# A two-layer GNN kernel: the layer norm of layer 0 moved in between the edge work, with smaller root products and a first pair in two halves

## The chip, the cores and the metric

One NeuronCore of a Trainium2 chip runs the whole program. The metric is the device time of one execution in microseconds, and the median of the runs is compared. The engines are TensorE (PE; PEld is its weight load), VectorE (DVE), ScalarE (ACT), GpSimd (POOL) and SyncE (SP). Each runs its own instructions in order, and they wait for one another on semaphores. A "q" behind a name (SPq, ACTq) is the engine's own sequencer, which issues DMAs.

## The reference, cut to what matters

The graph has 100,000 nodes with 16 features and 50,000 edges sorted by destination. Both layers are of the form `x = x + layer(relu(layernorm(x)))`. Layer 0, the one that is changed:

```
src, dst = edge_index
h   = silu(edge_attr @ W1 + b1)                 # [E, 64]
We  = (h @ W2 + b2).reshape(-1, 16, 16)         # a 16x16 matrix for each edge
msg = einsum('ei,eio->eo', x[src], We)
aggr = segment_sum(msg, dst) / maximum(segment_sum(1, dst), 1)
out = aggr + x @ root + bias
out = layernorm(out, ln_w, ln_b)
return silu(out + x)
```

Here `x` is already `relu(layernorm(x))`. Layer 1 computes an attention over the edges of each destination; nothing in it is changed.

## The kernel before

The edges are padded to 392 tiles of 128, one edge for each SBUF partition. A **chunk** is 8 tiles (`CT`) with 16 rows of nodes for each partition (`NS`); there are 49 chunks, 0 to 48. Two chunks are a **pair**; `i, q, b` name chunk `4i + 2q + b`, so q counts the pair (g = 2i + q) and b the chunk in it (b = 0 is called even here, b = 1 odd). Pairs 0 and 1 are written out, pairs 2 to 21 run in a hardware loop of 10 iterations of two pairs, and pairs 22, 23 and the single chunk of pair 24 are written out again. After layer 0 a **node stage** adds the sums of the nodes up, and layer 1 follows.

Nothing schedules the work: the order on each engine is the order in which the code is written, and the semaphores do the rest. For one pair of layer 0:

- **SP** `load_pair` (L437 to 444) loads the source indices and the chunk's own rows of x of the pair that is two ahead, once the normalised rows `hx` of this pair are there (`l0_hx`). `load_edges` and `load_split` load edge features. `put` (L460 to 468) writes the 8 running sums of the chunk before to `agg_tab`, each to a row whose number SP first loads into a register (`value_load`, L466); `keep_msg` (L470 to 475) writes the messages. In a chunk the order is load_pair and load_split (even only), put 0 and 1, load_edges, put 2, keep_msg.
- **POOL** `gather` (L674 to 683) fetches the rows x[src] of the pair with 16 indirect DMAs, once `load_pair` has landed.
- **DVE** does the layer norm of the pair's 48 rows for each partition. `row_sums` and `rows_less_mean` (L1420 to 1431) stand in the odd chunk of the pair before. `rows_scaled` (L1343 to 1353) stands ahead of the even chunk: it sums the squares, takes the reciprocal root with `rstd` (L1225 to 1232: a guess from the bits, then three Newton steps of three instructions) and scales. The 11 small instructions depend on one another. Then come for each chunk four rounds of `products` (L1359) and `sums` (L1370), and between them the 8 steps of `running` (L1407), which add the sums of the chunk before, then `places`, `split` (L1415) and `spread` (L1390).
- **PE** makes the edge matrices (`weights`, L766, four rounds, in banks 0 and 1), places the messages of the chunk before (`place_msg`, L776), transposes the chunk's rows of hx (L804), computes the next chunk's `hidden` (L786), and the root product: two groups of a matmul of 256 columns (128 of root, 128 of the identity, L819) and one with a row of ones that adds bias (L820).
- **ACT** copies the transposed rows (L1037), applies silu (`hidden`, L997), makes the one-hot matrices (L1005, L1008), copies the root product to `rr` and the rows themselves, with ln_b added, to `hb` (both L1045), squares the next pair's rows (L1013, in the odd chunk) and casts edge features (L1023).

`tot0`, `v0`, `y0`, `t0` are the small tiles of the norm; `xin` holds the rows, `sq` their squares.

## Time and profile before

| | us |
|---|---|
| median of 3 runs | 2063.95 (2063.92 to 2067.76) |
| the profiled execution, its time | 2072.52 |
| the profiled execution, its span | 2070.4 |
| its mean granted TensorE clock | 0.929 of full speed |
| PE busy | 1619.2 (78% of the span) |
| DVE busy | 1759.0 (85%) |
| ACT busy | 1154.5 (56%) |
| POOL busy | 1214.9 (59%) |

The profiled execution takes 2.1 us more than its span and 8.6 us (0.4%) more than the median. In its span, layer 0 starts its loop at about 111 us and leaves it at about 658 us, the node stage runs to about 898 us, and layer 1 takes the rest. Times of rows are microseconds from the start of the span. The number behind an engine and a line is that line of the kernel, and `x8` counts instructions that a row merges.

### The profile page before, as it was taken

The numbers are of one execution on the slowest core, as the hardware profiler recorded it, in microseconds if no ns is written. First come the engines' busy times: TensorE is split into PE (matmuls) and PEld (weight loads), VectorE is DVE, ScalarE is ACT, GpSimd is POOL, SyncE is SP. The second block draws the span as 40 slices with busy tenths as digits, with TensorE's granted clock in tenths as the row PEclk, the third lists the DMA queues.
The fourth block names the chain that finished last, engine by engine and source line by source line (L and its number), as shares of the span: only waits on it lengthen the run. The fifth ranks groups of instructions, "written<-read, shape, count | busy, mean of one in ns | idle before, by whom it ended". The sixth has DMA issues, their size and how long they took to land.

```text
span 2070.4 us, 39049 instructions
## 1 busy us (share of the span) xinstructions
PE 1619.2 (78%) x7733; PEld 1194.6 (58%) x7733; DVE 1759.0 (85%) x3495; ACT 1154.5 (56%) x2603; POOL 1214.9 (59%) x1196
## 2 busy tenths in 40 slices
PE   2688888888888757539989898988989898898911
PEld 1455555555555455317777776777777677777711
DVE  5888888888888849849989999999999999999852
ACT  1434444444444455117767777777777777777720
POOL 6555565655556000044777777777777777777531
PEclk9889999999999978869999999999999999999955
DMA  6533333333333252542222222222222222222165
GB/s 197 178 75 72 75 76 78 72 75 77 75 77 74 61 144 64 141 118 55 74 62 56 80 56 81 57 69 68 60 78 57 81 57 74 64 61 78 33 157 156
DMA packets 287575, 173.11 MB, mean 84 GB/s; under 512 B 103618, under 2 KB 269406, under 8 KB 287384
## 3 DMA queue, kind: packets, MB, share of 16 engines
q1 hardware_dynamic: 230100, 143.95, 24.5%
q0 software_dynamic: 38240, 9.70, 4.9%
q10 hardware_dynamic: 19142, 18.56, 2.7%
q14 instruction: 76, 0.62, 0.1%
q8 instruction: 17, 0.28, 0.1%
HBM read 104.85 MB, written 68.07 MB: 84 GB/s over the span
## 4 chain that ended last, share of the span: by engine, by line
PE 28%; DVE 21%; DMA 15%; issue 13%; ACT 8%; SPq 8%; POOL 6%; ACTq 1%; DVEq 1%; POOLq 0%
DMA arena<-in_dst_dram 9%; PE psum L766 8%; PE psum L786 4%; PE psum L776 3%; ACT arena L1005 3%; POOL ft_tab L721 3%; SPq L591 2%; DMA out_dram<-arena 2%; POOL arena L711 2%; DVE arena L1675 2%; DVE arena L1700 2%; DVE arena L1722 2%; SPq L621 2%; DVE arena L1683 2%; PE psum L925 1%
## 5 line engine op out<-in xcount | busy, mean ns | idle before, releaser
L711 POOL DMA_INDIRECT arena<-x_tab,arena x392 | 380.5, 971 | 311.8 <-DMA arena<-in_src_cols_dram 193.4
L680 POOL DMA_INDIRECT arena<-in_x_dram,arena x392 | 391.9, 1000 | 277.8 <-DMA arena<-in_x_dram 154.3
L721 POOL DMA_INDIRECT ft_tab<-arena x392 | 425.5, 1086 | 132.2 <-issue 112.1
L1675 DVE TENSOR_TENSOR arena<-psum,arena 128x512 f32<-128x512 f32 x392 | 268.5, 686 | 28.3 <-PE psum L894 23.0
L936 PE MATMUL psum<-arena 128*128 128x256 f32 x784 | 236.0, 393 | 41.3 <-ACT arena L1159 41.1
L766 PE MATMUL psum<-w_sb,arena 128*128 128x256 f32 x784 | 230.5, 445 | 34.7 <-ACT arena L997 28.5
L1700 DVE TENSOR_TENSOR_SCAN arena<-arena,psum 128x256 f32<-128x256 f32 x392 | 246.6, 672 | 0.2 <-PE psum L917 0.2
L894 PE MATMUL psum<-wstack,arena 99*128 99x512 bf16 x392 | 151.5, 387 | 85.5 <-DMA arena<-in_dst_dram 76.7
L766 PEld LDWEIGHTS psum<-w_sb,arena 128*128 128x128 f32 x784 | 166.4, 224 | 86.3 <-ACT arena L997 30.1
L947 PE MATMUL psum<-arena 128*128 128x256 f32 x784 | 201.4, 379 | 2.3 <-DVE arena L1683 2.3
L925 PE MATMUL psum<-arena 128*128 128x256 f32 x784 | 202.1, 380 | 0.0
L936 PEld LDWEIGHTS psum<-arena 128*128 128x128 f32 x784 | 140.9, 190 | 96.2 <-ACT arena L1159 81.0
L939 PE MATMUL psum<-arena,ident_sb 128*128 128x256 f32 x588 | 174.9, 379 | 0.0
L1359 DVE TENSOR_TENSOR arena<-psum,arena 128x512 f32<-128x512 f32 x196 | 134.6, 687 | 44.3 <-PE psum L766 41.3
L1165 ACT ACTIVATE arena<-psum 128x512 f32<-128x512 f32 x196 | 117.0, 597 | 87.5 <-PE psum L925 86.1
L997 ACT ACTIVATE arena<-psum,b_sb 64x512 f32<-64x512 f32 x98 | 61.5, 676 | 186.9 <-PE psum L786 186.8
L947 PEld LDWEIGHTS psum<-arena 128*128 128x128 f32 x784 | 148.7, 190 | 23.3 <-DVE arena L1683 3.1
L1728 DVE TENSOR_REDUCE arena<-arena 128x32 f32<-128x512 f32 x196 | 133.6, 681 | 30.3 <-DMA ft_tab<-arena 29.3
L1190 ACT ACTIVATE arena<-psum 128x512 f32<-128x512 f32 x147 | 87.3, 594 | 121.7 <-DVE arena L1722 120.0
L1722 DVE TENSOR_TENSOR arena<-arena 128x512 f32<-128x512 f32 x196 | 134.4, 686 | 9.2 <-ACT arena L1167 8.5
L925 PEld LDWEIGHTS psum<-arena 128*128 128x128 f32 x784 | 134.0, 191 | 10.5 <-issue 0.3
L1407 DVE SCALAR_TENSOR_TENSOR arena<-arena,psum 128x136 f32<-128x136 f32 x391 | 136.4, 349 | 3.1 <-PE psum L776 1.4
(201 smaller groups left out, 3359.5 us busy)
## 6 DMA issues: line engine op xcount, KB each, us to landing
agg_tab<-arena SPq DMA_DIRECT2D x392, 68.0 KB
arena<-flag_tab SPq DMA_DIRECT2D x49, 512.0 KB
arena<-in_dst_dram SPq DMA_DIRECT2D x49, 512.0 KB
row_tab<-arena SPq DMA_DIRECT2D x784, 4.0 KB
agg_tab<-arena ACTq DMA_DIRECT2D x4, 1666.0 KB
arena<-agg_tab SPq DMA_DIRECT2D x8, 816.0 KB, 4.9
arena<-in_x_dram SPq DMA_DIRECT2D x50, 128.0 KB, 2.2
arena<-in_x_dram,arena POOLq DMA_INDIRECT x392
```

Source lines behind the costliest of these rows:

```text
L680: pool.indirect_dma_start(out=xin[q][:, b, t, :], out_offset=None, in_=x, in_offset=bass.IndirectOffsetOnAxis(ap=src0[q][:, b * CT + t:b * ...
L711: pool.indirect_dma_start(out=rows1[b][:, t, :], out_offset=None, in_=x1_tab, in_offset=bass.IndirectOffsetOnAxis(ap=src1[b][:, t:t + 1], ...
L721: pool.indirect_dma_start(out=ft_tab, out_offset=bass.IndirectOffsetOnAxis(ap=sc1[b][:, t:t + 1], axis=0), in_=fts[b][:, t, :], in_offset= ...
L766: ins = pe.matmul(bank[s % 2][0:P, k * W:(k + 1) * W], hid[b][:, t * P:(t + 1) * P], w2_sb[:, :], start=True, stop=True)
L894: pe.matmul(bank[t][0:P, :], stk[b][:, (2 * s + t) * P:(2 * s + t + 1) * P], wstack[:, :], start=True, stop=True).then_inc(l1_A, 1)
L925: ins = pe.matmul(bank[5][0:P, t * W:(t + 1) * W], Sm[b][:, 2 * s + t, :], ex[q][:, t, :], start=True, stop=True)
L936: ins = pe.matmul(bank[4][0:P, t * W:(t + 1) * W], Lm[b][:, 2 * s + t, :], MT[q][:, t, :], start=True, stop=alone)
L939: ins = pe.matmul(bank[4][0:P, t * W:(t + 1) * W], ident_sb[0:P, 0:P], En[(k - 2) % 8][:, t, 1, :], start=False, stop=True)
L947: ins = pe.matmul(bank[6 + q][0:P, t * W:(t + 1) * W], Sm[b][:, 2 * s + t, :], wv[q][:, t, :], start=True, stop=True)
L1675: V.tensor_tensor(En[k % 8][:, t, :, :].rearrange("p m (o i) -> p m o i", i=C), bank[t][0:P, :].rearrange("p (m o i) -> p m o i", m=2, i=C ...
L1700: ins = V.tensor_tensor_scan(Mx[q][:, h, :], flg[b][:, 2 * s * P:(2 * s + 2) * P], bank[2][:, h * 2 * P:(h + 1) * 2 * P], 0.0, ALU.min, AL ...
L1722: V.tensor_tensor(at, ex[q], Rd[q], ALU.mult).then_inc(l1_at, 1)
```

## The change

Edits, all in layer 0 unless said:

- **Layer norm between the work.** For every pair after the first two, `row_sums` and `rows_less_mean` of the next pair stand in the even chunk, ACT's squares are in the even chunk too, and the sum of squares, the root and the scaling stand one by one between the instructions of the odd chunk. The scaling, which gives `hx`, is thus done before the next pair begins.
- **Root by a polynomial.** After the guess, the ratio v·y·y is corrected by one polynomial of degree 3 in place of three Newton steps: 8 instructions, not 11 (also in the node stage, twice).
- **Root product of 128 columns.** The identity half is gone: ACT copies `hx` to `hb` directly. The bias row becomes three bf16 parts that sum to it, with a bf16 matmul of 3 rows. `ln_b` is now added in the node stage, by one more bf16 matmul for each of its PSUM banks.
- **First pair chunk by chunk.** The rows of chunk 0 are normalised when its 8 gathers have landed, those of chunk 1 later. `place_rows` and `pick_tiles` move behind chunk 0. The clearing of `agg_tab` moves from ACT's queue to SP's, behind the first centring.

```diff
@@ DVE @@
-            def rows_scaled(i, q):
+            def rows_scaled(i, q, after):
                 g = 2 * i + q
-                dve.wait_ge(l0_sq, g + 1)
-                link(V.tensor_reduce(tot0, sq, X, ALU.add))
-                rstd(y0, v0, t0, tot0)
+                dve.wait_ge(s_dve, after)
                 wait_pos(dve, l0_ht, 2 * (g - 1))
+                wait_pos(dve, l0_hb, 2 * (g - 1))
                 V.scalar_tensor_tensor(hx[q]..., xi, 0.0, wide(y0, 2 * R), ALU.max, ALU.mult
                                        ).then_inc(l0_hx, 1)
-                dve.wait_ge(l0_hx, g + 1)
...
+                def even():
...
+                    sums(i, q, b, 2)
+                    if ln:
+                        m = row_sums(*nxt)
+                    running(3)
+                    if ln:
+                        rows_less_mean(*nxt, m)
+                    products(i, q, b, 3)
...
+                def odd():
+                    products(i, q, b, 0)
+                    if ln:
+                        m = squares_sum(*nxt)
+                    sums(i, q, b, 0)
+                    if ln:
+                        m = variance(m)
+                    products(i, q, b, 1)
...
+                    split(i, q, 0)
+                    running(6)
+                    if ln:
+                        rows_scaled(*nxt, m)
+                    spread(i, q, b, here)
+                    running(7)
...
+            dve.wait_ge(first_got, 128)
+            dve.wait_ge(l0_x[0], loaded(0, 0))
+            half_centred(0, first_c)
+            tile_places()
+            dve.wait_ge(first_sq, 1)
+            half_scaled(0, first_hx)
+            chunk(0, 0, 0, ln=False)
+            place_rows()
+            dve.wait_ge(l0_got[0], gathered(0, 0))
+            half_centred(1, l0_c)
             pick_tiles()
-            chunk(0, 0, 0)
-            chunk(0, 0, 1)
+            dve.wait_ge(l0_sq, 1)
+            half_scaled(1, l0_hx)
+            chunk(0, 0, 1, ln=False)
+            rows_less_mean(0, 1, row_sums(0, 1))
             edge_setup()
...
+            rows_scaled(0, 1, ch.now())
             columns()
             chunk(0, 1, 0)
@@ PE @@
                 for g in range(2):
-                    pe.matmul(bank[5][:, g * 2 * LC:(g + 1) * 2 * LC], hT[:, g, :], root_sb[:, :], start=True, stop=False)
-                    ins = pe.matmul(bank[5][:, g * 2 * LC:(g + 1) * 2 * LC], ones_row[:, :], bias_row[:, :],
-                                    start=False, stop=True)
+                    at_ = bank[5][:, g * LC:(g + 1) * LC]
+                    pe.matmul(at_, hT[:, g, :], root_sb[:, :], start=True, stop=False)
+                    ins = pe.matmul(at_, ones_row[:, :], bias_all[:, 0:LC], start=False, stop=True)
@@ ACT @@
-                if b == 1:
-                    squares(g + 1, 1 - q)
                     cast(i, q, 1)
                 else:
+                    if not first and not last:
+                        squares(g + 1, 1 - q)
@@ SP @@
+            sp.wait_ge(s_zero, 1)
+            sp.wait_ge(first_c, 1)
+            clear(sp, agg_flat, s_zeroed)
```

What this does to the order of instructions is seen at two places.

**DVE, the start of pair 1 in layer 0** (the pairs of the loop have the same order). `arena` is the buffer that holds all of these tiles; 128x48 are the small tiles of the norm, 128x768 is the scaling, 128x512 are `products` and 128x136 `running`. Before:

```order
L1232 SCALAR_TENSOR_TENSOR arena<-arena 128x48 [waits s_dve]
L1230 SCALAR_TENSOR_TENSOR arena<-arena 128x48 [waits s_dve]
L1231 TENSOR_TENSOR arena<-arena 128x48 [waits s_dve]
L1232 SCALAR_TENSOR_TENSOR arena<-arena 128x48 [waits s_dve]
L1351 SCALAR_TENSOR_TENSOR arena<-arena 128x768 [waits s_dve]
L1359 TENSOR_TENSOR arena<-psum,arena 128x512 [waits l0_w,l0_hx]
L1370 TENSOR_REDUCE arena<-arena 128x32 [waits l0_kept_even,l0_prod]
L1359 TENSOR_TENSOR arena<-psum,arena 128x512 [waits l0_w]
L1407 SCALAR_TENSOR_TENSOR arena<-arena,psum 128x136 [waits l0_acc,l0_A]
```

The odd chunk of that pair in the change, whose norm is the next pair's:

```order
L1464 TENSOR_TENSOR arena<-psum,arena 128x512 [waits l0_w,l0_hx]
L1424 TENSOR_REDUCE arena<-arena 128x48 [waits l0_sq]
L1475 TENSOR_REDUCE arena<-arena 128x32 [waits l0_kept_odd,l0_prod]
L1267 TENSOR_SCALAR arena<-arena 128x48 [waits s_dve]
L1464 TENSOR_TENSOR arena<-psum,arena 128x512 [waits l0_w]
L1270 TENSOR_SCALAR arena<-arena 128x48 [waits s_dve]
L1512 SCALAR_TENSOR_TENSOR arena<-arena,psum 128x136 [waits l0_acc,l0_A,l0_put_even]
L1475 TENSOR_REDUCE arena<-arena 128x32 [waits l0_prod]
L1273 TENSOR_TENSOR arena<-arena 128x48 [waits s_dve]
```

The row of dependent small instructions ahead of the products is gone, and each of them now stands between two instructions that don't depend on it.

**SP, the start of the program**, between the last of the first loads and the first `put`. Before:

```order
L458 DMA arena<-in_ea16T_dram 128x256
L441 DMA arena<-in_src_cols_dram 128x16 [waits l0_hx,s_zeroed,s_row]
L443 DMA arena<-in_x_dram 128x2x128 x2
L451 DMA arena<-in_ea8T_dram 8x1024 [waits l0_z]
L474 DMA msg_tab<-arena 128x8x16 [waits l0_msg]
L466 TENSOR_LOAD arena [waits l0_acc]
```

In the change:

```order
L488 DMA arena<-in_ea16T_dram 128x256
L440 DMA agg_tab<-arena 128x7x476 [waits first_c,s_zero]
L440 DMA agg_tab<-arena 128x7x476 x3
L562 DMA msg_tab<-arena 128x16
L470 DMA arena<-in_src_cols_dram 128x16 [waits l0_hx]
L473 DMA arena<-in_x_dram 128x2x128 x2
L481 DMA arena<-in_ea8T_dram 8x1024 [waits l0_z]
L504 DMA msg_tab<-arena 128x8x16 [waits l0_msg]
L496 TENSOR_LOAD arena [waits l0_acc,s_zeroed,s_row]
```

Five stores that ACT issued now stand in SP's queue, and the wait for the cleared table (`s_zeroed`) has moved from the load of pair 2 to the first `put`. In SP's loop nothing is added, removed or moved.

## Rows read from the trace of the kernel before

**Rows 1.** Stretch, length, busy us: PE, PEld, DVE, ACT, POOL; PEclk, DMA share, GB/s.

```profile
107.30:653.90 546.60, 456.62 (x1854) 286.61 (x1854) 470.80 (x1061) 255.78 (x640) 318.24 (x319) 0.94 0.34 75
412.70:416.90 4.20, 3.95 (x11) 2.68 (x12) 3.95 (x9) 0.38 (x1) 0.00 (x0) 0.59 0.59 129
```

**Rows 2.** Chain of waits over one pair: start us, us, what.

```profile
389.60 1.86 PE psum L786 x4
...
393.18 0.63 PE psum L819 x2
...
400.10 1.86 PE psum L786 x4
...
408.06 0.96 DVE arena L1348
```

**Rows 3.** Timeline of DVE in the same pair: start us, us, instruction.

```profile
387.58 0.35 DVE L1407 SCALAR_TENSOR_TENSOR arena<-arena,psum 128x136 f32<-128x136 f32 x1
```

**Rows 4.** SP's waits in the loop, 111.5 to 657.6 us: total, times, longest.

```profile
SPq L466 <- DVE arena L1407: 17.9, 11, 1.8
SPq L441 <- DVE arena L1351: 5.6, 2, 4.7
```

**Rows 5.** Timeline of SP over two pairs of the loop.

```profile
387.65 0.36 SPq L441 DMA_DIRECT2D arena<-in_src_cols_dram  x1
...
391.19 6.33 SPq L467 DMA_DIRECT2D agg_tab<-arena  x6
...
412.38 0.38 SPq L474 DMA_DIRECT2D msg_tab<-arena  x1
412.98 0.41 SPq L441 DMA_DIRECT2D arena<-in_src_cols_dram  x1
...
438.94 0.38 SPq L474 DMA_DIRECT2D msg_tab<-arena  x1
442.25 0.36 SPq L441 DMA_DIRECT2D arena<-in_src_cols_dram  x1
```

**Rows 6.** Timeline of POOL: first and last of the 16 gathers of one pair.

```profile
391.75 0.94 POOL L680 DMA_INDIRECT arena<-in_x_dram,arena  x1 [8.94 <-DMA arena<-in_x_dram]
...
411.70 0.95 POOL L680 DMA_INDIRECT arena<-in_x_dram,arena  x1 [0.30 <-issue]
```

**Rows 7.** Chain of waits: a plain load, the eighth gather, a last gather's landing.

```profile
3.32 2.59 DMA arena<-in_x_dram
...
15.81 0.94 POOL arena L680
...
920.13 3.65 DMA arena<-x_tab,arena
```

**Rows 8.** As rows 1: chunk 1, and chunks 2 and 3.

```profile
53.30:64.80 11.50, 11.07 (x50) 6.99 (x49) 10.59 (x22) 7.05 (x18) 8.75 (x10) 1.00 0.18 36
79.50:111.60 32.10, 26.07 (x94) 16.53 (x95) 27.66 (x66) 12.79 (x32) 15.73 (x16) 0.81 0.67 198
```

**Rows 9.** Timeline of SP and ACT's queue: clearing, loop entered and left, last messages.

```profile
15.87 9.55 ACTq L985 DMA_DIRECT2D agg_tab<-arena  x4
...
111.64 0.38 SPq L441 DMA_DIRECT2D arena<-in_src_cols_dram  x1
...
658.45 0.36 SPq L441 DMA_DIRECT2D arena<-in_src_cols_dram  x1
...
725.78 0.43 SPq L474 DMA_DIRECT2D msg_tab<-arena  x1
```

**Rows 10.** SP's waits at the start (to 111.5 us).

```profile
SPq L439 <- DVE arena L1351: 28.6, 1, 28.6
```

**Rows 11.** SP's waits behind the loop (657.6 to 760 us).

```profile
SPq L466 <- DVE arena L1407: 15.8, 6, 6.2
```

**Rows 12.** Timeline of DVE: one step of the root in the node stage.

```profile
791.70 0.56 DVE L1231 TENSOR_TENSOR arena<-arena 128x384 f32<-128x384 f32 x1
```

**Rows 13.** The page's groups: a bf16 matmul of 512 columns.

```profile
L894 PE MATMUL psum<-wstack,arena 99*128 99x512 bf16 x392 | 151.5, 387 | 85.5 <-DMA arena<-in_dst_dram 76.7
```

More of the change, by code:

```diff
@@ L428, in split_cols, with loaded, gathered @@
             return SPLITC if not (isinstance(i, int) and 2 * i + q == PAIRS - 1) else SPLITC // 2
+        def loaded(i, q):
+            return 48 * i + 16 * chunks_of(i, q) + 16 * q
+        def gathered(i, q):
+            return 256 * i + 128 * chunks_of(i, q) - 128 * (1 - q)
         def chunks_of(i, q):
@@ L675, in gather @@
                 n = chunks_of(i, q)
-                pool.wait_ge(l0_x[q], 48 * i + 16 + 16 * n)
+                first = isinstance(i, int) and i == 0 and q == 0
+                if first:
+                    pool.wait_ge(first_src, 16)
+                else:
+                    pool.wait_ge(l0_x[q], loaded(i, q))
                 pool.sem_inc(l0_gate, 1)
@@ new lines, in chunk, with half_centred @@
+                if not first:
+                    dve.wait_ge(l0_hx, 2 * i + q + 1)
+                if b == 0:
+                    even()
+                else:
+                    odd()
+            def half_centred(k, done):
+                n = slice(k * R, (k + 1) * R)
+                link(V.tensor_reduce(tot0[:, n], xin[0][:, k, :, :], X, ALU.add))
+                V.scalar_tensor_tensor(xin[0][:, k, :, :], wide(tot0[:, n], R), -1.0 / C, xin[0][:, k, :, :],
+                                       ALU.mult, ALU.add).then_inc(done, 1)
@@ L1506, in _ @@
             for c in range(4 * (PAIRS // 2 - 1), NCH):
-                chunk(c // 4, c // 2 % 2, c % 2)
+                chunk(c // 4, c // 2 % 2, c % 2, ln=c < NCH - 1)
             for t in range(CT):
```

258 lines of the change are left out of this document (177 added, 81 removed).

## The prediction

> **What bounds the kernel now.** I read the busy time by stretch first [rows 1]. The loop of layer 0 takes 546.6 us for 20 pairs, 27.33 us each. DVE is busy for 470.8 us of it, 23.5 us a pair, and PE for 456.6 us, 22.8 us a pair, at a mean granted clock of 0.94. No engine is full, so something is serial. The chain of waits [rows 2] shows it: from one `hidden` product (389.60) to the next (400.10) PE and ACT hand work to each other for 10.5 us, and on the step from the odd to the even chunk comes the layer norm on DVE, from 408.06 to 412.70, 4.6 us in which PE has little to do. PE's clock is then granted at 0.59 in the next 4.2 us [rows 1], a mix of its two levels, 1.2 and 2.4 GHz. By this reading alone the change takes the norm off the path and leaves 2 x 10.5 = 21.0 us for PE and ACT, 22.2 us with ACT's other work, or what DVE needs: 23.5 less 3 root steps of 0.24 us, that is 22.8 us.
>
> The third reading is the one on which my number rests: what SP does. SP waits in the loop for only 17.9 us in 11 waits, and for 5.6 us more in two waits that belong to the first iteration [rows 4]. All the rest is its own issuing. Six puts take 6.33 us, and after the last message store of the iteration's second pair (438.94) the next load comes 3.3 us later (442.25), where between the two pairs of an iteration it is 0.6 us (412.38 to 412.98) [rows 5]. So the way round the loop costs SP some 2.7 us. From 387.65 to 442.25 an iteration takes 54.6 us and holds one wait of about 1.6 us (17.9 / 11). SP's own work is thus 53.0 us an iteration, **26.5 us a pair**, 0.8 us below the pair's time now. Counted over the whole loop it is (546.1 - 17.9 - 5.6) / 20 = 26.1 us, the lower end. The change leaves SP's loop as it is.
>
> **The start.** The eighth gather is issued at 15.81 us [rows 7] and lands 2.6 to 3.7 us later, as a plain load (2.59) and an undisturbed last gather (3.65) do [rows 7]. DVE then has the bias parts to make, some 12 small instructions (about 3.5 us from 15.8 on), centres half the rows (1 us), makes the tile places (2.7 us) and takes root and scaling of half the rows (3 us): the first product stands at about 26 us. Chunk 1 is what counts. Its rows come when the sixteenth gather has landed, which now takes 7 us beside the clearing and lands at 33.5. Chunk 0 and `place_rows` (6 + 3.3 us) fill DVE to 35.5, then come the centring, `pick_tiles` (4.4 us) and root and scaling, with ACT's squares between, so chunk 1 starts at about 45.4, where it now starts at 53.3 [rows 8]. It takes 11.5 us [rows 8], and 14.7 us lie between it and chunk 2 at 79.5; three root steps fewer and an earlier first half of the norm bring chunk 2 to about 70.2. Chunks 2 and 3 take 32.1 us at a clock of 0.81 [rows 8]; with the next norm inside them I take 27.3. The loop is entered at 97.5 and not at 111.6 [rows 9]: **-14.3 us**, with -8 (the 32.1 us stay at worst and a little is lost besides) and -17 as ends. In the first iteration SP waits for other work before and after, so that I book nothing.
>
> The clearing moves behind `first_c` into SP's queue. The four stores take 9.55 us to issue on ACT [rows 9]. SP waits 28.6 us at this place for the first pair [rows 10], so they are covered: its first put is due only in chunk 1, behind 45 us, and needs the table cleared by then. If it isn't, SP is late by what is missing, a few us.
>
> The Trainium skill, "Perfetto Trace Analysis", section "DMA Optimizations", says that where descriptor generation is the bottleneck, DMAs may be balanced across the engines that can issue them. That speaks against giving ACT's stores to SP, the engine that I take for the bound: by it the start would lose up to 9.6 us more. The wait of 28.6 us [rows 10] speaks for no loss.
>
> **The loop.** The 11 dependent instructions and the scaling leave the path. Each now stands between independent ones; on DVE they cost their own busy time at most. The smaller root product takes from PE 4 matmuls of 0.63 us in a chunk [rows 2] and gives back about 0.8 us, so PE saves 1.7 us a chunk; but ACT's one-hot matrices are beside it and nearly as long, and I take 0.1 to 0.2 us on the path. ACT's two copies stay two. All of this would allow 22.2 to 22.8 us a pair. `put` needs the sums of the chunk before, which DVE then has early, `load_pair` needs `hx`, which is also early: SP stops waiting and sets the pace at 26.5 us: 20 x (27.33 - 26.5) = **-16.6 us**; with 26.1 us, -24.
>
> What is late next is the gather. In the present trace the pair loaded at 387.65 [rows 5] has its first gather at 391.75 and its last at 411.70 [rows 6], 24.0 us behind. With 2.6 to 3.65 us to land [rows 7] the rows are there 26.7 to 27.7 us after the load's issue. `row_sums` of these rows now stands in the even chunk of the next pair, and DVE's queue behind it holds `running` 3 to 5: about 0.95 + 0.35 [rows 3] + 0.96 + 0.7 + 0.35 + 0.3 + 0.7, 4.3 us at most, less where they overlap. The put that needs them is issued by SP about 25.3 (load to load within the iteration, 387.65 to 412.98 [rows 5]) + 5.5 = 30.8 us after that load, against 30.7 to 32 us for the sums. So the gather ring is even with SP, or up to 1.2 us late once in an iteration; over the loop's end SP is 2.7 us slower and the gather has room. DVE and PE will stand idle for about 4 us a pair, waiting for gathered rows, and PE's clock will fall after it as it does now, under the same cover.
>
> The Trainium skill, "TensorE: Matmul & The Clock Gate", section "HAM oscillation — how this bites in real kernels", says that waits between short bursts of matmuls return the array to half clock in each round. The trace agrees as far as it goes: 0.59 behind the norm's wait [rows 1]. By that alone the wait that I expect would keep costing what the old one did, and would give back the gain on PE, which SP hides.
>
> **Behind the loop** SP's last message store is 67.3 us after the pair 22 load [rows 9], and SP waits 15.8 us of it for `running` [rows 11]. SP's own work is 51.5 us, and 2.5 pairs at 22.2 us would need 55.5; since DVE comes in ahead of SP, I take a gain of **-13.5 us**, with -11.8 and -15.8 as ends.
>
> **The node stage.** Two roots with three steps fewer of 0.56 us [rows 12] and their gaps: 6 x 0.59 = -3.5 us. One more matmul in each of 16 banks, bf16 of 512 columns: 0.387 us [rows 13] at most where PE is the bound, 0.2 where it is hidden in part, +3.2 to +6.2; I take +4.2, near the row. Net **+0.7 us**.
>
> **Sum.** -14.3 - 16.6 - 13.5 + 0.7 = -43.7 us. The profiled execution took 2072.5 us, 8.6 more than the median. It becomes 2028.8 with a span of about 2027, and the median 2063.95 becomes **2020 us**. A measurement of this kernel can tell about 4 us, 0.2%, from no change.
>
> **The rivals.**
>
> 1. *The serial norm was the only bound.* If SP's issue time shrinks when it need not wait, or if its items are waits in disguise, the loop runs at 22.8 us a pair or 22.2: 20 x 3.7 to 4.3 us more gain, 1935 to 1946 us. Against it stand the long unbroken rows of SP, 6.33 us for six puts, whoever is late [rows 5]. Chance 0.04.
> 2. *The gathered rows take the place of the norm.* DVE stops at `row_sums`, in front of the sums that SP writes, later than SP needs them. Each iteration gives SP 1 to 2.4 us to wait, as the upper landing of 3.65 us has it [rows 7]; SP's delay moves the next load and with it the next gather, so it isn't recovered. 10 x 1 to 2.4 = 10 to 24 us back: 2030 to 2044, likeliest 2036. It decides when landing takes over about 2.7 us. Chance 0.2.
> 3. *The clock stays down, and the kernel is slower.* PE's work is 22.83 x 0.94 less 3.4 for the root product, about 18 us a pair at full clock and 36 at half. If the wait for gathered rows in each pair holds the clock at 1.2 GHz throughout, PE is the bound at 36 us: 22 x 8.7 = +190 us, 2210. It decides from about 29.3 us of PE time a pair, where the 43.7 us gained elsewhere are lost. For it: 0.59 and 0.81 in stretches behind a wait [rows 1, 8]. Against it: the present loop has a wait of about 4 us in each pair too, and still a mean of 0.94 [rows 1]. Chance 0.05.
> 4. *The start doesn't follow*, because the clearing is late or chunk 1's rows are: some 8 to 14 us lost, 2028 to 2034. Chance 0.07, and it joins the second.
>
> **How the numbers follow.** The forecast case has 0.62, from 2012 (26.1 us a pair and the long ends elsewhere) to 2028. With the second and fourth case the range is 2010 to 2042. The first and the third lie outside, with what is left over. Faster by over 0.2%: 0.92; within 0.2%: 0.03; slower: 0.05.
>
> **What the new profile would show.** SP's waits in the loop near zero, and its load still 3.3 us behind the message store where the loop turns; the loop's stretch near 530 us, entered at about 97 and left at about 628; DVE waiting some 4 us a pair for gathered rows at `row_sums`; the first product at about 26 us; the last message store near 682; the node stage within 1 us of now. The reading of SP is wrong if the loop's stretch falls below 515 us, or if SP's waits grow beyond 20 us. The second rival is right if these waits end on DVE's sums behind the gather.

## The result and the profile after

| | before | after |
|---|---|---|
| median | 2065.57 us (2063.92 to 2067.76, 4 runs) | 2046.64 us (2041.20 to 2049.96, 4 runs) |
| the profiled execution, its span | 2070.4 us | 2039.4 us |
| its mean granted TensorE clock | 0.929 | 0.915 |

The ratio of after to before is 0.9893 [0.9875, 0.9912]: the change is 1.1% faster, some 22 us; the two medians lie 18.9 us apart. The forecast was a gain of 43.7 us to 2020 us, with 2010 to 2042 as the range. The direction was right, the size about double of what came, and the time lies 4.6 us above the range.

The two profiled executions are further apart (31 us) than the medians, so the terms below are read from the traces and their sum is held against the ratio. Start, loop and end of layer 0 are SP's rows, as in [rows 5, 9]; the timeline of SP after:

```profile
98.83 0.41 SPq L470 DMA_DIRECT2D arena<-in_src_cols_dram  x1
...
398.45 0.41 SPq L470 DMA_DIRECT2D arena<-in_src_cols_dram  x1
399.05 0.98 SPq L473 DMA_DIRECT2D arena<-in_x_dram  x2
...
422.81 0.38 SPq L504 DMA_DIRECT2D msg_tab<-arena  x1
426.25 0.36 SPq L470 DMA_DIRECT2D arena<-in_src_cols_dram  x1
426.84 1.65 SPq L473 DMA_DIRECT2D arena<-in_x_dram  x2
...
638.10 0.42 SPq L470 DMA_DIRECT2D arena<-in_src_cols_dram  x1
...
694.89 0.43 SPq L504 DMA_DIRECT2D msg_tab<-arena  x1
```

The loop is entered at 98.8 us, not at 111.6, and takes 539.3 us where it took 546.8. The way round the loop (422.81 to 426.25) costs 3.4 us, where between the two pairs of an iteration (397.85 to 398.45) it is 0.6 us; both are as in the kernel before. New is the pair of loads at 426.84, which takes 1.65 us where the one at 399.05 took 0.98 us. SP's waits in the loop (98.8 to 638.1 us) are 5.8 us, 5.1 of them in the first iteration. Before they were 18.9 us: the rows of [rows 4] add up to 23.5, but their wait of 4.7 us ended at 111.5 us, ahead of the loop's first load. After:

```profile
SPq L496 <- DVE arena L1512: 5.8, 4, 3.8
```

The same view of DVE, and the busy time of the loop (columns as in rows 1) with two stretches of 4 us. They follow a wait of DVE for gathered rows that ended at 399.2 us, behind which PE waited for DVE in its turn:

```profile
DVE arena L1530 <- DMA arena<-in_x_dram,arena: 54.1, 18, 5.0
DVE arena L1512 <- PE psum L816: 18.9, 18, 5.2
```

```profile
98.80:638.10 539.30, 419.78 (x1793) 285.82 (x1791) 441.27 (x1009) 260.58 (x641) 320.87 (x319) 0.90 0.33 77
404.20:408.20 4.00, 3.18 (x16) 3.10 (x17) 4.00 (x10) 1.13 (x4) 3.38 (x3) 0.72 0.42 108
408.20:412.20 4.00, 4.00 (x12) 1.94 (x12) 3.84 (x14) 0.00 (x0) 2.83 (x3) 0.85 0.28 67
```

The serial norm [rows 2] is gone: DVE's work fell from 470.8 [rows 1] to 441.3 us, and what it waits for now is `row_sums` (L1530), 54.1 us for gathered rows. PE idles there too, and its mean clock in the loop fell from 0.94 to 0.90. All this goes on beside SP, which hardly waits.

In the node stage (from the last put to layer 1's first load of source indices) the time rose from 163.9 to 169.3 us. The lines of PE by form in that stretch have the added matmuls, 25 of them:

```profile
L916 PE MATMUL psum<-bias_all,ones_row 3*128 3x512 bf16 x24 | 9.9, 413 | 0.0
L916 PE MATMUL psum<-bias_all,ones_row 3*128 3x256 bf16 x1 | 0.3, 278 | 0.0
```

### The profile page after: what moved, and what is told of

It is laid out like the page before. It is cut to its first block, busy times and chain, and to the rows that moved or that the text cites. A ratio compares the mean times of both kernels' runs of the same rounds, so it can differ in the third digit from the quotient of the medians.

```text
span 2039.4 us, 38834 instructions
## 1 busy us (share of the span) xinstructions
PE 1587.1 (78%) x7660; PEld 1189.3 (58%) x7660; DVE 1717.4 (84%) x3437; ACT 1156.6 (57%) x2603; POOL 1214.2 (60%) x1196
## 4 chain that ended last, share of the span: by engine, by line
issue 20%; POOL 17%; DVE 16%; SPq 15%; DMA 15%; PE 12%; ACT 3%; DVEq 1%; POOLq 0%; ACTq 0%
POOL arena L720 6%; POOL ft_tab L761 6%; DMA arena<-in_dst_dram 6%; POOL arena L751 4%; SPq L496 4%; SPq L497 3%; DMA out_dram<-arena 2%; DVE arena L1876 2%; SPq L657 2%; DMA ft_tab<-arena 1%; DVE arena L1851 1%; SPq L627 1%; DMA arena<-in_x_dram,arena 1%; DVE arena L1898 1%; PE psum L973 1%
## 5 line engine op out<-in xcount | busy, mean ns | idle before, releaser
L720 POOL DMA_INDIRECT arena<-in_x_dram,arena x392 | 396.9, 1013 | 253.8 <-DMA arena<-in_x_dram 126.7
L806 PE MATMUL psum<-w_sb,arena 128*128 128x256 f32 x784 | 223.1, 428 | 42.8 <-DVE arena L1464 39.2
L806 PEld LDWEIGHTS psum<-w_sb,arena 128*128 128x128 f32 x784 | 157.4, 214 | 78.8 <-DVE arena L1464 50.1
L816 PE MATMUL psum<-arena 128*128 128x136 f32 x784 | 140.4, 332 | 77.4 <-DVE arena L1495 46.5
L816 PEld LDWEIGHTS psum<-arena 128*128 128x128 f32 x784 | 119.0, 225 | 139.2 <-issue 94.1
L984 PEld LDWEIGHTS psum<-arena 128*128 128x128 f32 x784 | 140.4, 190 | 99.6 <-ACT arena L1200 84.7
L995 PEld LDWEIGHTS psum<-arena 128*128 128x128 f32 x784 | 149.1, 191 | 26.8 <-DVE arena L1859 6.5
L1512 DVE SCALAR_TENSOR_TENSOR arena<-arena,psum 128x136 f32<-128x136 f32 x391 | 136.4, 349 | 25.4 <-PE psum L816 21.4
## 6 DMA issues: line engine op xcount, KB each, us to landing
agg_tab<-arena SPq DMA_DIRECT2D x4, 1666.0 KB, 12.8
```

Source lines behind the costliest of these rows:

```text
L720: pool.indirect_dma_start(out=xin[q][:, b, t, :], out_offset=None, in_=x, in_offset=bass.IndirectOffsetOnAxis(ap=src0[q][:, b * CT + t:b * ...
L806: ins = pe.matmul(bank[s % 2][0:P, k * W:(k + 1) * W], hid[b][:, t * P:(t + 1) * P], w2_sb[:, :], start=True, stop=True)
L816: ins = pe.matmul(bank[6 + (b + part) % 2][:, (t - 3 * part) * LM:(t - 3 * part + 1) * LM], hot[b][:, t, :], mx[b][:, t, :, :].rearrange(" ...
L984: ins = pe.matmul(bank[4][0:P, t * W:(t + 1) * W], Lm[b][:, 2 * s + t, :], MT[q][:, t, :], start=True, stop=alone)
L995: ins = pe.matmul(bank[6 + q][0:P, t * W:(t + 1) * W], Sm[b][:, 2 * s + t, :], wv[q][:, t, :], start=True, stop=True)
```

## The experiments

All medians of one group of runs are held against the kernel before on the same chip, whose own median there was 2070 to 2074 us. On that scale the change is about 2050. An "iteration" is the distance from one load of an even-numbered loop pair to the same load of the next iteration; of the ten, the first and the last are left out of the means. The last column is the mean time in which SP stands still behind the branch that closes the loop.

| run | median us | ratio to before | loop us | iteration us | SP behind the branch, us |
|---|---|---|---|---|---|
| before (first profile) | | | 546.8 | 54.7 | 2.5 |
| after (first profile) | | 0.9893 [0.9875, 0.9912] | 539.3 | 53.7 | 2.6 |
| change_again | 2049.55 | 0.9885 [0.9850, 0.9920] | 541.6 | 54.0 | 2.6 |
| extra_register | 2035.79 | 0.9826 [0.9791, 0.9862] | 524.4 | 52.0 | 0.26 |
| sp_relief | 2013.48 | 0.9712 [0.9683, 0.9741] | 501.1 | 49.5 | 0.23 |
| relief_early | 1999.44 | 0.9647 [0.9614, 0.9681] | 485.9 | 47.6 | 0.22 |
| pad_before_loop | 2023.32 | 0.9768 [0.9739, 0.9798] | 511.6 | 50.9 | 0.26 |
| pad_six | 2029.36 | 0.9790 [0.9766, 0.9815] | 511.5 | 51.0 | 0.25 |
| pad_two | 2062.34 | 0.9947 [0.9929, 0.9964] | 549.1 | 55.0 | 2.7 |
| early_pad | 2011.71 | 0.9716 [0.9691, 0.9741] | 506.0 | 50.2 | 0.26 |
| edges_early | 2016.85 | 0.9734 [0.9713, 0.9754] | 505.2 | 50.6 | 2.7 |
| edges_early_pad | 1994.11 | 0.9609 [0.9583, 0.9636] | 482.9 | 47.7 | 0.25 |
| no_ln_b | 2038.63 | 0.9843 [0.9819, 0.9868] | 541.3 | 53.8 | 2.7 |
| poly_only | 2063.79 | 0.9957 [0.9940, 0.9974] | 545.2 | 54.7 | 2.5 |
| serial_pad | 2069.22 | 0.9986 [0.9968, 1.0004] | 546.1 | 54.6 | 0.26 |
| serial_warm | 2036.92 | 0.9833 [0.9816, 0.9850] | 523.0 | 52.2 | 0.26 |
| old_relief | 2118.20 | 1.0205 [1.0183, 1.0228] | 582.5 | 58.2 | 0.23 |
| old_pad | 2087.02 | 1.0072 [1.0044, 1.0100] | 558.8 | 55.9 | 2.5 |
| old_pad_five | 2074.62 | 1.0007 [0.9993, 1.0022] | 546.2 | 54.7 | 0.26 |

### Is SP the bound after the change?

**change_again**: the changed kernel, unedited.

> The changed kernel once more, with a profile of its own. In the result above the profiled executions of the two kernels lie 31.3 us apart and the medians 18.9 us. If executions of one kernel differ by a scatter that lies in the loop of layer 0, the loop's stretch in this profile (539.3 us from SP's load of pair 2 to the load of pair 22 in the first one) is some 3 to 8 us longer at an execution time nearer to 2047. If the scatter lies elsewhere, the stretch is 539 us again within 1 us.

The loop is 541.6 us, 2.3 us longer, of which one iteration of 56.1 us has the most. The start is 1.1 us longer and the node stage 1.9. So the scatter of this kernel is spread over its parts, and its terms are known to about 2 us each.

**extra_register** doubles one register load of SP in each chunk:

```diff
                     row = sp.value_load(row_t[0:1, bass.ds(c * CT + t, 1)], min_val=0, max_val=NJ + T - 1)
+                    if t == 7:
+                        row = sp.value_load(row_t[0:1, bass.ds(c * CT + t, 1)], min_val=0, max_val=NJ + T - 1)
```

> The change, with one more load of a row number into a register on SP ahead of the last put of each chunk. It has no other use. Theory (SP's own issuing sets the pace of the loop): each such load adds 0.5 to 0.8 us to SP, so 49 of them add 25 to 39 us to the time, and the loop's stretch grows by 20 to 32 us. Rival (the gathered rows set the pace, SP only follows): SP has slack and the time rises by less than 10 us.

Both theories missed: with more work on SP the kernel is 14 us *faster* than the change. In the timeline of SP the last two puts of a chunk take 2.06 us, 0.55 more than in the change, as expected. But the way round the loop has shrunk:

```profile
414.18 2.06 SPq L499 DMA_DIRECT2D agg_tab<-arena  x2
416.51 0.38 SPq L506 DMA_DIRECT2D msg_tab<-arena  x1
417.57 0.36 SPq L470 DMA_DIRECT2D arena<-in_src_cols_dram  x1
418.14 0.98 SPq L473 DMA_DIRECT2D arena<-in_x_dram  x2
```

From the message store to the load it is 1.06 us in place of 3.44, and the two loads of x behind it are back at 0.98 us. The chain of waits of the change names what was there in their place, time in which SP waits for nothing that the profile shows:

```profile
422.81 0.38 SPq L504
423.36 2.61 issue
425.97 0.06 SPq L568
```

So I had to add a theory: SP stops to fetch its instructions, and where it does depends on where the loop lies in its program.

**sp_relief** moves the edge loads and the message stores to ACT's queue.

`queued` stands in ACT's chunk behind the copies and the squares; it loads the edges of chunk c + 2 and stores the messages of chunk c - 1.

```diff
@@ SP @@
-                a = after(i, q, b, 2)
-                if full or 4 * a[0] + 2 * a[1] + a[2] < NCH:
-                    load_edges(*a)
                 if not first:
                     put(*before(i, q, b), 2)
-                keep_msg(i, q, b)
...
@@ ACT @@
                 if b == 1:
+                    queued(i, q, b)
                     cast(i, q, 1)
                 else:
                     if not first and not last:
                         squares(g + 1, 1 - q)
+                    queued(i, q, b)
```

> The change, with the load of edge features and the store of messages of each chunk issued by ACT instead of SP. SP is relieved of about 3.1 us a pair (0.85 + 0.7 us a chunk). Theory (SP sets the pace, and the gather ring is next, about 25.6 us a pair): the loop falls from 26.9 to about 25.6 us a pair, some 25 us in the loop and 30 us in all, against the change, to about 2017. DVE's waits for gathered rows stay. Rival (the gather ring already sets the pace): within 8 us of the change.

2013 us, as the theory had it, but not by its steps. DVE's waits for gathered rows did not stay: from 160 to 560 us they fell from 42.0 to 12.9 us, and SP now waits. The waits of SP and of DVE in that stretch:

```profile
SPq L496 <- DVE arena L1536: 39.1, 33, 2.3
DVE arena L1499 <- DMA msg_tab<-arena: 23.2, 19, 2.0
```

So SP is no longer the bound here; DVE waits for the messages' buffer, which ACT stores later than SP did. Most of the gain is again the stops, which this shorter body doesn't have: the loop is 38.2 us shorter than in the change, and pad_before_loop below, which takes away the stops alone, has 27.7 us of that.

### Where the stops are

A record is one instruction of SP in the trace, a DMA, a register operation or a branch. An iteration of SP has 295 records in the kernels with the original loop body, and 199 records of SP stand ahead of it in the change. A gap of over 0.3 us that waits for nothing stands 8, 136 and 264 records into the iteration (0.67 to 0.95, 0.38 and 0.35 us), beside the one of 2.6 us at the branch. That is behind 207, 335 and 463 records of the program, 128 apart. In the kernel before, 193 records stand ahead and the gaps come 14, 142 and 270 records into the body: the same boundaries. In the change the body, from 199 to 493, touches four stretches of 128 records. Three experiments move it; a register load is three records.

The expectations of pad_two and old_pad_five give these places as 499, 501 and 502. I had counted one pass of the body too many, less one record (294 here), so their 501 is 207. The distances in them are the same.

**pad_before_loop** has three idle register loads ahead of the loop, so that the body begins at 208, just behind the boundary, and touches three stretches:

```diff
+            for t in range(3):
+                sp.value_load(row_t[0:1, t:t + 1], min_val=0, max_val=NJ + T - 1)
             with sp.Fori(1, PAIRS // 2 - 1) as i:
```

> The change, with three register loads of no use on SP once, ahead of its loop. In the change SP stands still for 2.6 us after the branch at the loop's end and 0.35 to 0.9 us at four other places of each iteration, without waiting for anything; in extra_register, whose code is longer, these are gone but for 0.26 us behind the branch. Theory (where the loop's instructions lie decides whether SP has to fetch them in the iteration): the instructions are shifted as a whole, the places of the small stops move or go and the stop at the branch shrinks; the loop takes up to 4 us less an iteration, limited by the gathered rows to about 2 us, so 10 to 25 us in all. Rival (the length of the body, or what stands in the iteration, decides): the same stops at the same places, the time of the change within 5 us.

From the second iteration on all stops are gone (the first still pays 0.35 us at 335 and at 463), and the kernel is 26 us faster than the change for nothing but three loads of no use:

```profile
409.40 0.38 SPq L504 DMA_DIRECT2D msg_tab<-arena  x1
410.47 0.36 SPq L470 DMA_DIRECT2D arena<-in_src_cols_dram  x1
411.03 0.98 SPq L473 DMA_DIRECT2D arena<-in_x_dram  x2
```

**pad_six** has six loads, and the body begins at 217, still in three stretches.

> The change with six idle register loads once ahead of SP's loop, where pad_before_loop has three and ran 26 us faster than the change. Theory (the place of the code decides): another place, so the stop behind the branch may be anything from 0.26 to 2.7 us and its time follows from the stops in the trace: loop = that of pad_before_loop (511.6 us) plus 10 times what the stops take beyond 0.26 us an iteration, within 4 us. Rival (the loads themselves help, by the state in which SP enters the loop): as pad_before_loop or better, whatever the stops.

The same loop to 0.1 us (511.5), no stops. **pad_two** has two, and the body begins at 205, two records short of the boundary.

> The change with two idle register loads ahead of SP's loop, one less than pad_before_loop. Theory (the body may touch three blocks of 128 records but not four): it begins at record 499, still ahead of the boundary at 501, so the stops are back: 2.6 us behind the branch and three others at 2, 130 and 258 records into the iteration, 53.4 to 54 us an iteration, a time of 2040 to 2050 as the change. Rival (any load helps, or the place matters gradually): under 2035, with 51 us an iteration.

The stops stand exactly where the theory put them, 2, 130 and 258 records into the iteration, and 2.6 to 2.9 us behind the branch. The way round the loop is 5.7 us, with the branch's stop and the first of the others in it:

```profile
428.04 0.38 SPq L504 DMA_DIRECT2D msg_tab<-arena  x1
433.74 0.36 SPq L470 DMA_DIRECT2D arena<-in_src_cols_dram  x1
```

The iteration is 55.0 us, 1.3 us longer than in the change, since the first stop has grown to 1.9 us. One idle register load more or less decides about 39 us (2062 beside 2023). The mere presence of the loads is ruled out. The forecast of the places held, but the time, 2062 us, is above the 2040 to 2050 expected, since the theory had no price for the first stop.

The count fits every profile of this case. The eight whose body touches four stretches (before, after, change_again, no_ln_b, poly_only, pad_two, old_pad, edges_early) have all the stops in every iteration; the eleven whose body touches three have none behind the first iteration. And all 19 stop 0.34 to 0.38 us the first time that SP passes 207, 335, 463, 591 and 719 records, outside the loop too. That SP fetches its instructions there is my reading of it; the trace shows the places and the times.

The Trainium skill, "Runtime: NRT & Kernel Launch", section "Instruction fetch mechanics", says that a taken branch whose target lies outside the two pages at hand must fetch its page before it goes on. This fits the 2.6 us behind the branch. It gives a page as 256 instructions; here the stops are 128 records apart and a body in three such stretches has none, and the measurement decides.

### Which bound comes next?

**early_pad** is pad_before_loop with `load_pair` issued ahead of the last puts of the odd chunk before, and nine iterations in SP's loop in place of ten, the last being written out:

```diff
                 if b == 0:
-                    p = after(i, q, 0, 4)
-                    if full or 2 * p[0] + p[1] < PAIRS:
-                        load_pair(p[0], p[1])
+                    if not full and 2 * i + q < 2:
+                        load_pair(*after(i, q, 0, 4)[0:2])
...
+                if b == 1:
+                    p = after(i, q, 0, 6)
+                    if full or 2 < 2 * i + q + 2 and 2 * p[0] + p[1] < PAIRS:
+                        load_pair(p[0], p[1])
```

> pad_before_loop with the loads of a pair issued about 4 us earlier, ahead of the last puts of the odd chunk before (nine iterations in SP's loop). Nothing moves to ACT. Theory (SP's issuing alone is 49.5 us an iteration, and the gather ring holds pad_before_loop at 50.8): 49.5 to 49.8 us an iteration if this place of the code has no stops, else that plus the stops of the trace; 8 to 14 us faster than pad_before_loop; DVE's waits for gathered rows fall below 1.5 us a pair. Rival (SP isn't the bound at this point): below 49 us an iteration.

By the medians it is 12 us faster than pad_before_loop: 7 us by the loop's entry (95.1 us for 101.9) and 6 by the loop, less 3 that are lost behind it. In the waits of DVE from 160 to 560 us, of pad_before_loop and of early_pad, the wait for gathered rows falls from 39.3 to 3.9 us:

```profile
DVE arena L1532 <- DMA arena<-in_x_dram,arena: 39.3, 15, 5.4
```

```profile
DVE arena L1429 <- ACT arena L1050: 31.1, 16, 2.7
...
DVE arena L1535 <- DMA arena<-in_x_dram,arena: 3.9, 8, 1.3
```

The iteration is 50.2 us where it was 50.9, against the 49.5 expected of SP alone, and SP waits 2.0 us in those 400. So SP's issuing is the bound again, and the gathered rows cost only 0.7 us an iteration, though DVE had waited some 2.5 us a pair for them. The new wait, for ACT's squares, lies under SP's cover like the old, by this reading; no run takes it away.

**relief_early** joins the early load and sp_relief; **edges_early** the same, with the message stores left on SP; **edges_early_pad** adds three idle loads.

> As sp_relief, and SP also issues the loads of a pair about 4 us earlier, ahead of the last puts of the odd chunk before (SP's loop has 9 iterations, the last is written out). Theory: both bounds give way, SP at 23.7 us a pair and the gather ring at about 23.5 to 24, so the loop takes about 480 us in place of 539 and the whole about 1975 to 1990; DVE's wait at row_sums goes below 1.5 us a pair. Rival (PE and ACT's ring, with the clock held down by idle stretches, is next at 25 us or more): no better than sp_relief by over 8 us.

> As relief_early, but SP keeps the message stores, so only the edge loads are ACT's. In relief_early DVE waits 16.7 us in 400 for the messages' buffer, since ACT issues the store late. Theory: this wait goes, SP has 23.2 to 23.9 us a pair if it isn't held by its fetches, DVE's 22 us are next: 23.2 to 24 us a pair against 24.3, 5 to 20 us faster than relief_early, about 1985. Rival (SP's fetches come back where the code lies otherwise): 25 us a pair, 2010 or more.

> edges_early with three idle register loads ahead of SP's loop. edges_early has 2.7 us behind the branch and 50.6 us an iteration. Theory: if this place frees SP, 50.6 - 2.4 - up to 1 = 47.2 to 48.2 us an iteration or less, 24 to 34 us faster than edges_early, about 1985, and level with or below relief_early (1999). Rival (the place falls badly again): as edges_early, 2017.

relief_early, at 1999 us, came 9 us above the range expected. Its loop is near what was expected (485.9 us for 480), but DVE now waits for the messages' buffer (16.7 us of 400), since ACT stores late, and behind the loop the last put comes 13 us behind the last message store in place of 9. edges_early lost to the stops: its body of 282 records begins at 198 and touches four stretches, the stops stand 9, 137 and 265 records into it, at 207, 335 and 463 as in the change, and it pays 2.7 us at the branch; the rival was right about 2017 us. edges_early_pad moves the body's start by nine records, to 207, the boundary itself. Its body lies in three stretches, has no stops, and is the fastest kernel here, 1994 us, 0.9609 [0.9583, 0.9636] of before and some 56 us below the change. Its waits of DVE from 160 to 560 us are small and spread, with DVE busy for 364.7 us of the 400:

```profile
DVE arena L1480 <- PE psum L808: 14.6, 13, 1.2
DVE arena L1440 <- ACT arena L1047: 8.8, 13, 0.8
```

### What held the kernel before?

**poly_only** is the kernel before with the polynomial alone in `rstd`.

> The kernel before with the root by the polynomial alone, nothing else. Theory (the norm is serial and SP lies 0.8 us a pair below it): three dependent steps of 0.24 us fewer take 0.73 us from each of 20 pairs of the loop and from the others, 14 to 17 us, and 3.5 us in the node stage: 15 to 20 us in all, most of the change's own gain of 25 us in the same job. Rival (the steps are hidden, or SP holds the loop already): under 8 us.

In all it is 9 to 10 us faster, between what the theory and the rival said. The node stage gained 5.3 us (158.6 for 163.9), more than the 3.5 expected, and the loop was entered 3.1 us earlier; the iterations gained nothing. The loads of a loop pair, of poly_only:

```profile
383.34 0.36 SPq L443 DMA_DIRECT2D arena<-in_src_cols_dram  x1
...
437.97 0.36 SPq L443 DMA_DIRECT2D arena<-in_src_cols_dram  x1
```

54.63 us apart, as from 387.65 to 442.25 [rows 5], though from the sum of squares to the first product DVE takes 3.98 us and not 4.76. Nor did SP hold it, for it still waits 11.3 us in the 400 us from 160 on.

**serial_pad** is pad_before_loop with the norm of the loop in its old place (row sums, centring and squares in the odd chunk, the rest in a row ahead of the even one):

```diff
+                if b == 0 and not (isinstance(i, int) and i == 0):
+                    dve.wait_ge(l0_sq, 2 * i + q + 1)
+                    link(V.tensor_reduce(tot0, sq, X, ALU.add))
+                    rstd(y0, v0, t0, tot0)
+                    rows_scaled(i, q, ch.now())
```

> pad_before_loop with the layer norm of the loop put back to where it was: centring in the odd chunk, squares on ACT in the odd chunk, sum, root by the polynomial and scaling in a row ahead of the even chunk. All else of the change stays. Theory (the interleave is what frees 3.8 us an iteration once SP doesn't stop): the loop takes 54 to 55 us an iteration again, 30 to 40 us more in all than pad_before_loop, so about 2055 beside 2023. Rival (SP's stops were the whole of it): within 10 us of pad_before_loop.

46 us slower than pad_before_loop, 34.5 us of it in the loop and 11.6 between the loop and the last put; 30 to 40 were expected. With SP free of stops, the interleave is worth this much. And the loop again takes 54.6 us an iteration, with the shorter root, root products of half the size and no stops on SP; seven of its ten iterations lie between 54.61 and 54.62 us:

```profile
402.48 0.36 SPq L470 DMA_DIRECT2D arena<-in_src_cols_dram  x1
...
457.09 0.36 SPq L470 DMA_DIRECT2D arena<-in_src_cols_dram  x1
```

**serial_warm** fills PE's wait for the norm with matmuls whose result nobody reads:

```diff
+                    if b == 0 and not (isinstance(i, int) and i == 0):
+                        wait_pos(pe, l0_rootc, c)
+                        for _ in range(7):
+                            pe.matmul(bank[5][:, 256:512], ident_sb[:, :], w2_sb[:, :], start=True, stop=True)
                     pe.wait_ge(l0_hx, 2 * i + q + 1)
```

> serial_pad with seven matmuls of no use on PE ahead of its wait for each pair's norm in the loop and behind it, 256 columns each, into the free half of a bank. Theory (the clock falls in the wait for the norm, and the cold stretch behind it is what holds the loop at 54.6 us whatever the work): with PE busy the granted clock stays above 0.97, the cold stretch of about 4 us a pair goes and with it 1.5 to 2 us a pair: 50.6 to 52 us an iteration, 25 to 40 us less in all than serial_pad. Rival (another ring of that length): 54.6 us an iteration again, or more by what the matmuls take.

The busy time from 160 to 560 us (columns as in rows 1), of serial_pad and of serial_warm:

```profile
160.00:560.00 400.00, 298.65 (x1301) 191.12 (x1299) 336.88 (x733) 190.14 (x475) 241.86 (x237) 0.94 0.33 75
```

```profile
160.00:560.00 400.00, 336.39 (x1573) 228.91 (x1572) 351.53 (x771) 198.53 (x494) 255.95 (x247) 1.00 0.34 79
```

The granted clock is at its upper level of 2.4 GHz throughout, and most iterations take 51.6 to 52.1 us: 32 us less in all, for work that is thrown away. The cold stretch behind each wait for the norm held this loop. It may also be why cuts elsewhere gave nothing, since the cold time didn't shrink with the wait. In the 8 us from the start of the even chunk's products on, the clock is 0.79 in the kernel before and 0.79 in poly_only:

```profile
412.70:420.70 8.00, 7.75 (x23) 4.41 (x24) 7.75 (x18) 2.22 (x6) 3.06 (x3) 0.79 0.39 87
```

```profile
408.10:416.10 8.00, 7.34 (x22) 3.65 (x22) 7.44 (x18) 1.61 (x4) 2.72 (x3) 0.79 0.38 88
```

In poly_only it stands later against the work, spread over the first 8 us (0.76 and 0.82 in the 4 us from 408 and from 412), where before it was nearly all in the first 4 (0.57, then 1.00 from 416.7 on). Why the period comes out the same to 0.03 us is not settled by this.

**old_relief** is the kernel before with sp_relief's edit; **old_pad** and **old_pad_five** are the kernel before with three and with five idle loads ahead of SP's loop.

> The kernel before, with the edge loads and message stores issued by ACT instead of SP, as in sp_relief. Theory (in the kernel before, the serial norm on DVE with the chain through PE and ACT sets 27.3 us a pair and SP lies just under it): relief of 3.1 us a pair on SP brings only what SP's waits for put buffers cost, 0 to 12 us. Rival (SP was the bound before as well): 25 us or more, as in sp_relief.

> The kernel before, with three idle register loads ahead of SP's loop. Theory (before, PE, ACT and the serial norm set 54.6 us an iteration and SP waits 1.6 us of it): less stopping on SP only turns into more waiting: within 5 us of the kernel before. Rival (SP's stop behind the branch delays the gathers and the edge loads that the others need): the loop falls by 1 to 2.5 us an iteration, 10 to 25 us.

> The kernel before with five idle register loads ahead of SP's loop: its body begins at record 502, behind the boundary. Theory: no stops on SP, less than 0.3 us behind the branch; since TensorE's cold stretch and the serial norm hold this loop, it still takes 54.6 us an iteration, and the time is within 6 us of the kernel before (about 2070 in these jobs). Rival (SP's stops held the loop before as well): 50 to 53 us an iteration, 2050 or less.

old_relief is inconclusive on what it was made for: I put ACT's message store ahead of its squares, where it waits for DVE, and the squares are in front of the norm. DVE waits 35.6 us in 400 for the messages' buffer. old_pad kept its stops: the body began at 202, five records short of the boundary, and the stops stood 5, 133 and 261 records into it. It ran 14 us slower, where at most 5 were expected, so stops can hurt this kernel too, depending on where they fall (the first, of 1.3 us, is now inside `load_pair`). old_pad_five begins at 208: no stops, waits of 26.7 and 10.8 us in 400 in their place, and a time equal to before, ratio 1.0007 [0.9993, 1.0022]. So in the kernel as it was, SP's stops did not matter.

### The node stage

**no_ln_b** leaves out the 25 matmuls that add ln_b:

```diff
-                    pe.matmul(at_, ident_sb[:, :], hb[:, cols], start=False, stop=False)
-                    ins = pe.matmul(at_.rearrange("p (a m) -> p a m", m=LC), ones_row[:, :],
-                                    bias_all[:, LC:].rearrange("p (a m) -> p a m", a=1)
-                                    .broadcast_to([3, at_.shape[1] // LC, LC]), start=False, stop=True)
+                    ins = pe.matmul(at_, ident_sb[:, :], hb[:, cols], start=False, stop=True)
```

> The change without the 25 bf16 matmuls that add ln_b in the node stage (ln_b is left out of the result, nothing else). Theory (they stand on PE's path there): 25 x 0.41 = 10 us less, the stretch from the last put to layer 1's first load falls from 169.3 to about 159, as in poly_only (158.6). Rival (they are hidden in part, as forecast, and something else made the node stage longer): 3 to 6 us less.

The stretch is 159.8 us, 9.5 less than in the first profile of the change and 11.5 less than in the second. The full price of the matmuls, 25 x 0.41 = 10.2 us, lies between, so they stand on the path unhidden.

## Why the prediction missed

| term | forecast us | first profile | second profile |
|---|---|---|---|
| start, to the loop's entry | -14.3 | -12.8 | -11.8 |
| loop | -16.6 | -7.5 | -5.2 |
| from the loop's exit to the last put | -13.5 | -10.5 | -10.6 |
| node stage | +0.7 | +5.4 | +7.3 |
| sum | -43.7 | -25.4 | -20.3 |

The two ratios give -22 and -24 us, so these four terms account for the result. Layer 1 was 5.5 and 4.4 us shorter in the two profiles though nothing in it was changed. Over the 19 profiles of this case it takes 1166 to 1178 us, so this is scatter; it makes the first profiles differ by more than the medians.

- **The start** was right in mechanism and size: the first product at 25.4 us (forecast 26), chunk 1 at 45.1 (45.4), the loop at 98.8 (97.5). The clearing cost SP nothing that anyone waited for: with the store behind it, it was issued from 19.8 to 32.1 us, and then SP waited 12.9 us for the first pair's normalised rows. The rule weighed there, in the Trainium skill, "Perfetto Trace Analysis", section "DMA Optimizations", is for a case where issuing is the bottleneck, and at the start it was not.
- **The loop's bound** was named rightly. After the change SP sets the pace; DVE and PE wait for gathered rows in its shadow, and SP's waits are 5.8 us.
- **The price of SP was the step that failed**: "SP's own work is thus 53.0 us an iteration". I took its 53.0 us as a property of the loop body, since no instruction of it was changed. They were 49.5 to 50.2 us of issuing (the trace less its stops, and early_pad) and 3.6 us of stops at a branch and three boundaries, and the six more records ahead of the loop moved the stops: one of them now falls inside `load_pair`, takes 0.7 to 0.9 us instead of 0.35, and makes the iteration 53.6 to 53.8 us. That is 6 us over the loop. The sum took a size that belongs to one placing of the code for a constant of the loop. The lower end of the price, 26.1 us a pair, also took off a wait of 4.7 us that lies ahead of the loop; without it the same count gives (546.8 - 18.9) / 20 = 26.4 us.
- **The first iteration** was booked at nothing, which failed too. It takes 58.6 us, 5.6 us over the 53.0, with 5.1 us of waits for `running`, where SP is ahead of DVE's sums. The last iteration gave 2.1 us back.
- **Behind the loop** the gain was 3 us smaller than taken, and 1.3 us short of the nearer end given for it (-11.8), 2.5 pairs at DVE's pace. What took the rest stays open.
- **The node stage** was mis-sized by a count: I took 16 matmuls for 25, and discounted their price. They cost 9.5 us (no_ln_b), and the shorter root gave 5.3 us (poly_only). Their sum, +4.2, is most of what the first profile shows; the other 1 to 3 us are open.
- **The reading of the kernel before** was incomplete without changing the number. I had SP 0.8 us a pair under the bound and so thought that little was to be had beyond. What held the loop was the norm together with the cold stretch behind it (serial_warm), and SP's stops played no part (old_pad_five). The polynomial and the smaller root product gave nothing in the loop (poly_only, serial_pad).
- **The rivals**: the gathered rows did not take the norm's place, but they were the next bound, 0.7 us an iteration once SP had no stops (early_pad). The clock did not hold the changed kernel: it was 0.90 in the loop, under SP's cover. The start followed, to 1.5 us in the first profile.

## What to carry to other kernels

When an engine that only issues DMAs hardly waits, it is the bound, and its time has two parts: what it issues, and where it stops for nothing that the profile shows. Look for "issue" gaps behind the branch of a hardware loop and count the records between them, since adding any instruction ahead of the loop can create or remove them; a few idle instructions were worth 26 us here, more than the whole change. And a wait that cools TensorE costs more than its length: if cuts in front of it leave the period as it was, fill the wait with idle matmuls once, to see what the cold stretch costs.

## What the runs showed of the hardware

- In every iteration SP stopped at boundaries 128 records apart when a loop body touched four such stretches, 2.5 to 2.9 us at the branch and 0.35 to 2.1 us at each of three boundaries. When the body touched three, it stopped there in the first iteration alone, with 0.22 to 0.26 us at the branch. Eight profiles are of the first kind and eleven of the second, without an exception. The places in pad_two and their absence in old_pad_five were forecast.
- Outside the loop SP stopped 0.34 to 0.38 us at the same boundaries (463, 591 and 719 records into its program, where the loop didn't hold them) in all 19 profiles.
- Four kernels with a serial norm (before, poly_only, serial_pad, old_pad_five) ran at least half of their iterations at 54.57 to 54.64 us, with different work on PE, DVE and SP.
- Seven idle matmuls in each wait raised the granted clock in the loop from 0.94 to 1.00 and took 1.5% from the time of the kernel (serial_pad and serial_warm).
